# Offset convolution of a deformable layer: positions instead of products spread over the column groups of TensorE

**Profiler page.** The page is one execution under the profiler, slowest core; times in us unless marked ns, Lnnn a source line. Parts: engine busy times, 40 slices in busy tenths (PEclk is TensorE's granted clock), DMA queues, the critical chain, the costliest instruction groups (busy, mean ns, idle before and its releaser), DMA issues. The chain is left out here.

```text
span 5084.9 us, 80754 instructions
## 1 busy us (share of the span) xinstructions
PE 4836.2 (95%) x27152; PEld 2685.3 (53%) x27152; DVE 4278.3 (84%) x10922; ACT 2368.7 (47%) x5656; POOL 2249.5 (44%) x2311
## 2 busy tenths in 40 slices
PE   7889999999999999999999999999999999999999
PEld 4545554455545555455554555545554555544555
DVE  6848898888988889888898888898888988988666
ACT  2244444344453444534444344444444344444887
POOL 0004444444444444444444444444444444445775
PEclk9999999999999999999999999999999999999999
DMA  5447888878897788978889788897888978789998
GB/s 180 150 152 264 280 282 312 292 270 282 271 337 277 269 283 281 329 266 277 285 282 333 256 288 273 281 337 254 285 281 282 329 264 278 273 289 345 409 409 357
DMA packets 495157, 1455.21 MB, mean 286 GB/s; under 512 B 47636, under 2 KB 117660, under 8 KB 494492
## 3 DMA queue, kind: packets, MB, share of 16 engines
q0 software_dynamic: 331776, 1208.11, 67.8%
q1 hardware_dynamic: 162972, 241.94, 13.4%
HBM read 1313.27 MB, written 136.59 MB: 285 GB/s over the span
## 5 line engine op out<-in xcount | busy, mean ns | idle before, releaser
L820 POOL DMA_INDIRECT G<-table,IDX x2304 | 2248.6, 976 | 2794.6 <-DVE V L1496 2020.2
L839 PE MATMUL ps<-VT,s_wconv 128*128 128x512 f32 x4608 | 2251.4, 612 | 53.8 <-DVE R L1274 45.5
L1496 DVE SCALAR_TENSOR_TENSOR V<-G,WT,V 128x256 f32<-128x256 f32 x4032 | 1767.5, 479 | 107.9 <-DVE V L1496 3.6
L1216 ACT ACTIVATE VT<-ps 128x512 f32<-128x512 f32 x1152 | 684.4, 594 | 2194.6 <-PE ps L1055 2187.2
L839 PEld LDWEIGHTS ps<-VT,s_wconv 128*128 128x128 f32 x4608 | 816.8, 192 | 856.6 <-issue 810.1
L1483 DVE SCALAR_TENSOR_TENSOR V<-G,WT 128x256 f32<-128x256 f32 x2304 | 1020.3, 479 | 246.4 <-ACT G L1202 200.4
L1202 ACT ACTIVATE G<-G,WT 128x256 f32<-128x256 f32 x1844 | 841.8, 499 | 73.3 <-DMA G<-table,IDX 72.6
L1236 DVE TENSOR_TENSOR E<-ps,s_band 128x512 f32<-128x512 f32 x1024 | 648.3, 682 | 221.3 <-PE ps L901 142.8
L1055 PEld LDWEIGHTS ps<-s_ident,V 128*128 128x128 f32 x4032 | 503.6, 142 | 596.5 <-issue 593.3
L1055 PE MATMUL ps<-s_ident,V 128*128 128x128 f32 x4032 | 611.3, 274 | 37.2 <-DVE V L1496 36.6
L877 PE MATMUL ps<-XN,s_wqk 128*128 128x512 f32 x1024 | 487.5, 604 | 11.8 <-ACT XN L1115 11.1
(11 more groups left out here) (108 smaller groups left out, 3342.9 us busy)
## 6 DMA issues: line engine op xcount, KB each, us to landing
table<-E SPq DMA_DIRECT2D x256, 256.0 KB
G<-table,IDX POOLq DMA_INDIRECT x2304, 6.2
X<-in_x SPq DMA_DIRECT2D x64, 512.0 KB, 8.2
x<-X SPq DMA_DIRECT2D x64, 512.0 KB, 6.9
R<-x SPq DMA_DIRECT2D x64, 512.0 KB
out<-R SPq DMA_DIRECT2D x64, 512.0 KB, 6.8
G<-in_x SPq DMA_DIRECT2D x56, 512.0 KB, 4.2
XN<-in_x SPq DMA_DIRECT2D x7, 512.0 KB, 10.0
```

The costliest lines, as they stand in the source:

```text
L820: e.indirect_dma_start(G[a % NG][:, :], None, T[b % 2], bass.IndirectOffsetOnAxis(ap=IDX[:, col:col + 1], axis=0)).then_inc(d_g[a % NG], 16)
L839: mm = e.matmul(CV[oh][:, :], s_wconv[:, h, t, oh * P:(oh + 1) * P], VT[U % 2][:, h, :], start=(t == 0 and h == 0), stop=(t == 8 and h == 1))
L1216: e.activation(VT[U % 2][:, :, 2 * P * pair:2 * P * (pair + 1)], BK[banks.place[use]][:, :].rearrange("p (h n) -> p h n", h=2), ACT.Copy). ...
L1496: e.scalar_tensor_tensor(vt[:, :], gt[:, q * C:(q + 1) * C], WT[:, col, q:q + 1], vt[:, :], ALU.mult, ALU.add).then_inc(lerp[q - 1], 1)
```

**Timings so far.**

| | before |
|---|---|
| time, median of 3 runs | 5086.77 us (5084.35 to 5088.66) |
| the profiled execution | 5086.71 us, span 5084.9 us, mean granted clock 0.989 |
| TensorE matmuls, busy | 4836.2 us (95%), 27152 instructions |
| TensorE weight loads, busy | 2685.3 us (53%), 27152 instructions |
| VectorE, busy | 4278.3 us (84%) |
| ScalarE, busy | 2368.7 us (47%) |
| GpSimd, busy | 2249.5 us (44%) |
| largest group on TensorE: contraction (L839) | 2251.4 us, 4608 records |
| offset convolution, long products (L1013) | 244.9 us, 2048 records |
| offset convolution, short products (L1020) | 40.1 us, 512 records |

**Reference program.**

```python
x = x + layer0(_gn(x), w_qkv, w_kg, b_kg, alpha, beta, w_proj)
x = x + layer1(_gn(x), w_off, b_off, w)

def layer1(x, w_off, b_off, w):          # x: 8, 256, 64, 64
    om = conv3x3(x, w_off) + b_off       # 27 outputs: 18 offsets, 9 masks
    off = om[:, :18]; mask = sigmoid(om[:, 18:27])
    py, px = base positions + off
    v = bilinear samples of x at (py, px), times mask   # 9 taps
    return einsum('bckhw,ock->bohw', v, w)
```

**Change tried.** Before, product n of the 16 (8 taps, 2 halves) goes to column group n % 4 over all 512 positions, and the last tap is split into four products of 256 positions. The four groups thus hold four partial sums, and four products with a selection matrix add them while turning them. After, column group q makes all 18 products for its own quarter of the positions (two rows, 128 columns); the groups hold finished sums of different positions, and one transpose of 128 x 128 turns them. The copy on ScalarE in between is 128 x 128 instead of 128 x 512. The weight of the step "ot" in the list goes from 4 to 2, and the selection matrix and its load are gone.

```diff
-          ... "om": 7, "ot": 4, ...
+          ... "om": 7, "ot": 2, ...
-        OM = LS
+        OM = LS[:, 0:P]
@@ TensorE, "om"
-                    for n in range(8 * jj, min(8 * jj + 8, 16)):
+                    for n in range(6 * jj, 6 * jj + 6):
                         tap, h = divmod(n, 2)
                         ky, kx = divmod(tap, 3)
-                        q = n % 4
-                        mm = e.matmul(BK[banks.place[use]][32 * q:32 * q + 32, :].rearrange("p (r w) -> p r w", w=W),
-                                      s_woff[:, h, tap, :], pd_view(g)[:, h, ky:ky + RO, kx:kx + W], start=(n < 4), stop=False)
-                    if jj == 2:
-
                         for q in range(4):
-                            h, part = divmod(q, 2)
-                            r = RO // 2 * part
-                            mm = e.matmul(BK[banks.place[use]][32 * q:32 * q + 32, W * r:W * (r + RO // 2)].rearrange("p (r w) -> p r w", w=W),
-                                          s_woff[:, h, 8, :], pd_view(g)[:, h, 2 + r:2 + r + RO // 2, 2:2 + W], start=False, stop=True)
+                            mm = e.matmul(BK[banks.place[use]][32 * q:32 * q + 32, 0:P].rearrange("p (r w) -> p r w", w=W),
+                                          s_woff[:, h, tap, :], pd_view(g)[:, h, ky + 2 * q:ky + 2 * q + 2, kx:kx + W],
+                                          start=(n == 0), stop=(n == 17))
@@ TensorE, "ot"
-                    for i in range(4):
-                        mm = e.matmul(BK[banks.place[use]][:, 27 * i:27 * i + 27], OM[:, P * i:P * i + P], s_selo[:, :],
-                                      start=True, stop=True)
-                    mm.then_inc(filled(use)[0], 1)
+                    e.transpose(BK[banks.place[use]][:, 0:P], OM, s_ident[:, :]).then_inc(filled(use)[0], 1)
@@ ScalarE, "om.out"
-                    e.activation(OM[:, :], BK[banks.place[use]][:, :], ACT.Copy).then_inc(freed(use)[0], 1)
+                    e.activation(OM, BK[banks.place[use]][:, 0:P], ACT.Copy).then_inc(freed(use)[0], 1)
@@ VectorE, "w.pos"
-                    tv3 = BK[banks.place[use]][:, 0:108].rearrange("p (t k) -> p t k", t=4)
+                    tv3 = BK[banks.place[use]][:, 0:P].rearrange("p (t k) -> p t k", t=4)
```

More of the change, by code:

```diff
@@ L43 @@
 COLLECT, TURN = 3, 2
-NFIRST, NCONST = 9, 8
+NFIRST, NCONST = 9, 7
 NST, ST = 6, 4
@@ L50 @@
           "qkv": 6, "s": 5, "ext": 6, "lt": 3, "soft.max": 5, "soft.mix": 9, "soft.turn": 3, "sel": 5, "pv": 8,
-          "proj": 7, "proj.end": 8, "tp": 7, "om": 7, "ot": 4, "w.pos": 5, "w.mix": 11}
+          "proj": 7, "proj.end": 8, "tp": 7, "om": 7, "ot": 2, "w.pos": 5, "w.mix": 11}
 class Rotation:
@@ L488, in build @@
 def build(nc, x, wqk, wv, wn, wkx, bkg, alpha, beta, wproj, woff, boff, wconv,
-          ident, g8, selx, selp, band, selo, base, out):
+          ident, g8, selx, selp, band, base, out):
     NB = x.shape[0]
@@ L513, in build @@
         s_idb = sb("s_idb", [P, P], BF16)
-        s_selo = sb("s_selo", [P, 27])
         s_base = sb("s_base", [P, 4, 18])
@@ L731, in _ @@
                              (s_wproj[:, :, :], wproj.rearrange("(h p) o -> p h o", p=P)),
-                             (s_selo[:, :], selo), (s_base[:, :, :], base)):
+                             (s_base[:, :, :], base)):
                 e.dma_start(dst, src).then_inc(d_const, 16)
@@ L1555, in layouts @@
     a["band"] = bd.reshape(P, 3, 2 * W)
[L1556 to L1559, removed]
     t, k = np.arange(4), np.arange(9)
```

**Estimate beforehand.** The prediction took TensorE, busy in 95% of the span, as the bound. Convolution +130 us and turn -57 us gave +73 us, taken as +60 for absorbing waits: 5147 us, range 5065 to 5225 us.

**After the run.** The kernel needs nearly the same time, 0.26% less.

The changed kernel takes 5073.26 us (median of 14 runs, 5068.88 to 5077.73), the kernel before 5085.41 us in the same comparison (14 runs, 5083.71 to 5089.04): 12 us less, ratio 0.9974, 95% interval 0.9966 to 0.9982. The prediction said 5147 us.

A forecast was written before the change was run, and what follows sets the result against it.

The forecast's parts named there:

- TensorE sets the pace in the offset phase.: Offset phase: contractions are always ready, so a microsecond added to TensorE adds close to a microsecond to the end.
- a few waits absorb some of an added cost: TensorE's few waits for VectorE may absorb some of the added +73 us, so +60 us was taken.
- The four small products become one transpose, 57 us less.: Turn on TensorE: four selection products, 66.6 us, become one transpose a chunk at 152 ns, about 10 us: 57 us saved.
- A record of 128 columns costs 45 ns, so that the convolution takes 130 us more.: Offset convolution on TensorE: 9216 short records at 45 ns cost 415 us, 130 us more than before.
- a straight line: Record price on TensorE: a line through 53 ns at 171 columns and 119.6 ns at 512 gives 45 ns at 128.
- The strongest way to the other side: Convolution at 30 ns a record, 276 us, saves 9 us, turn 57 us: about 5025 us; chance of faster 0.17.

**Why the prediction was wrong.**

The change gained 12 us (ratio 0.9974, interval 0.9966 to 0.9982) where 60 us of loss were forecast, with a chance of 0.17 for faster. The time is just inside the range of 5065 to 5225 us, but on the other side of the kernel before. **The main cause of the gain is the turn: one 128 x 128 transpose in place of four products of 27 columns takes TensorE's row from 66.6 to 19.8 us.** With the four products put back under the new convolution the kernel took 5084.01 us, beside 5084.99 us of the kernel before. With the transpose alone put under the old convolution it took 5077.17 us, 8 of the 12 us; the other 4 are not explained.

- "TensorE sets the pace in the offset phase." Right for the kernel before, though its contractions were not always ready (45.5 us of waits for VectorE): with VectorE's busy time cut by 37 us, by scaling fewer columns, it took 5084.59 us, beside 5085.14. It stopped being true through the change itself. The forecast let a few waits absorb some of an added cost and never asked what happens if TensorE gets lighter.
- "The four small products become one transpose, 57 us less." The mechanism was right, the size a little off: the row fell by 46.8 us. The transpose was priced at 152 ns, its share in runs of four transposes, and a single one counts 310 ns in the row, of which its own end is hidden behind the next product; from start to start it holds TensorE for 0.17 us.
- "A record of 128 columns costs 45 ns, so that the convolution takes 130 us more." This is the step that failed. Measured: 30.8 ns a record, 283.8 us after, 285.0 us before, 1.2 us less. The 45 ns came from a straight line through the products with the selection operand of layer 0, priced at (98.8 + 64.0) / 3072 = 53 ns. Those two rows can't be added. They are two shapes that alternate in one burst on four column groups, and each row is the union of its own records, so the time in which both run is in each. Without shapes kept apart the same trace of before says:

```profile
L916 PE MATMUL ps<-E,s_selx 128*32 128x168 f32 (+1 forms) x3072 | 126.2, 311 | 25.3 <-DVE E L1236 25.3
```

  126.2 us, not 162.8: 41 ns a record. A straight line through 41 ns instead of 53 would have given 31 ns at 128 columns, some 286 us for the convolution. And a burst in the timeline of before says more:

```profile
1208.59 1.95 PE L916 MATMUL ps<-E,s_selx 128*32 128x176 f32 x48
1210.47 1.98 PE L839 MATMUL ps<-VT,s_wconv 128*128 128x512 f32 x4
```

  From its start to the start of the next product it is 1.88 us for 48 records, 39 ns each. By columns alone, the 119.6 ns of the long products (244.9 us for 2048 records of 512 columns) give 40 ns at 171 columns and 30 ns at 128. So the rows of before showed no price for a record by itself, and 30 ns a record was the estimate to make.
- "The strongest way to the other side: the price goes by columns alone, about 5025 us." The mechanism was the true one, and its saving on TensorE, 66 us, was estimated too high (48 measured). But most of even that never reached the end. The first contraction of a chunk waits longer for VectorE (64.0 us in total, 45.5 before), and behind the longer waits the granted clock fell more often (133.5 us at the lower level, 111.3 before). Six waits of 2.85 to 3.51 us, one in each of the first six images, make up 18.6 us, and a stretch at the lower level begins at each. **VectorE's load is what holds the rest back:** with fewer columns scaled on VectorE in both kernels (its busy time fell by 37 us before the change and 40 us after it), the change was worth 40.6 us (5084.59 to 5044.03), and these six waits were gone. Moving the addition that TensorE waited for ahead in VectorE's queue helped little: the changed kernel with that move took 5071.60 us and the kernel before with it 5079.88, and the wait turned up at the transposes.
- The list of steps played no part. The weight of the turn went from 4 to 2, but the code raises every weight to at least 4, so both kernels walk the same order.

The Trainium skill, page "TensorE: Matmul & The Clock Gate", section "Part 3: Packing small matmuls — row/col tiling", says that products with few output rows run at the same time when each lands in its own column group. This trace agrees: a record of 512 columns takes 119.6 ns of TensorE on four column groups, and 489 ns in the contraction, which fills the array (2251.4 us for 4608). The Trainium skill, same page, section "Wait — 56ns, not 53.3ns?", says that matmuls never start closer than about 25 ns to each other, however few their columns. By that rule 9216 records could not have taken less than an estimated 230 us, which would not have changed the forecast of this change. In the trace of the convolution cut into products of 64 columns it doesn't hold: 151 records came within 2.57 us, the last of them 0.22 us long, so they started (2.57 - 0.22) / 150 = 16 ns apart. The measurement decides: spread over column groups they come closer, though with the gaps between such bursts that convolution took (323.4 + 119.6) / 18432 = 24 ns a record.

**What to carry to other kernels.**

Never add the busy times of rows that run at the same time: take the union over both, or a burst's start-to-start time in the timeline, before pricing a record. Where a change makes the bounding engine lighter, ask how far the next one is behind: here VectorE, at 84% over the whole span, was busy for 96 of 100 us in the offset phase, and it let through 12 of 48 us. To see whether such a bound moved, take work from the suspected engine in both kernels: some 40 us less of VectorE's busy time were worth 1 us before the change and 29 us after it.

**What the runs showed of the hardware.**

- Cutting fp32 products on four column groups from 512 to 128 columns, at the same number of columns in all, cost nothing: 285.0 us in 2560 records and 283.8 us in 9216. The weight loads, 109 ns each, overlapped one another and the matmuls.
- At 64 columns the same columns took 323.4 us plus 119.6 us of gaps without a releaser, 69 of them, up to 4.5 us long. Within an offset phase they stand 127 or 128 matmul records of TensorE apart, or a multiple of that. This points to the supply of instructions to the engine; it was not tested.
- A product of 27 moving columns on a fresh 128 x 128 fp32 stationary operand takes TensorE 0.23 us from start to start (0.91 us for four), more than the 0.17 us of a whole 128 x 128 transpose.
- After a wait of 2.85 us the granted clock was 0.63 over a stretch of 4 us, and four contraction records took 3.36 us in place of 1.95. A wait of 1.87 us stands 8 us behind the first contraction of an image in both kernels. In the first six images before, no stretch at the lower level begins there; after the change one does in three of the six. Why it does in some images and not in others was not tested.
